# The second attention laid out one pair per turn on all engines

**Profile.** One profiled execution on the slowest core, in us unless ns is written; L12 is line 12 of the kernel. 1 busy time (PEld: TensorE's weight loads), 2 busy tenths in 40 slices (PEclk: granted clock), 3 DMA queues, 4 the chain that ended last, 5 costly groups with the idle time before them and its releaser, 6 DMA issues.

```text
span 352.3 us, 8257 instructions
## 1 busy us (share of the span) xinstructions
PE 264.8 (75%) x2762; PEld 223.2 (63%) x2762; DVE 259.0 (74%) x684; ACT 174.1 (49%) x383; POOL 179.5 (51%) x234
## 2 busy tenths in 40 slices
PE   5688578887787969959999999723754576587954
PEld 4587455665566948839999987422533355487854
DVE  5899769999998387524666755665766766999992
ACT  3668466666662051225666644403322236568761
POOL 2545727898875017187776705476755345430000
PEclk9989969999999566978999999955555559999998
DMA  7115300103101100012443451111110000000001
GB/s 250 52 32 197 159 2 4 60 3 87 31 0 33 32 1 0 0 32 67 107 106 96 98 72 40 37 30 40 45 30 22 16 2 0 2 1 31 17 31 45
DMA packets 14145, 16.78 MB, mean 48 GB/s; under 512 B 2288, under 2 KB 11504, under 8 KB 13984
## 3 DMA queue, kind: packets, MB, share of 16 engines
q1 hardware_dynamic: 11840, 11.72, 10.7%
q0 software_dynamic: 2272, 4.66, 6.1%
HBM read 11.72 MB, written 4.65 MB: 46 GB/s over the span
## 4 chain that ended last, share of the span: by engine, by line
DVE 39%; PE 22%; issue 19%; POOL 12%; DMA 4%; ACT 2%; DVEq 0%; SPq 0%; POOLq 0%; ACTq 0%
POOL arena_f L1766 5%; DVE arena_f L1232 5%; DVE xn L1164 4%; POOL arena_f L1774 4%; DVE rowmax L1222 4%; DVE arena_f L1608 3%; DMA arena_f<-xn_rows,ids 3%; DVE arena_f L1627 2%; PE ps L455 2%; DVE moments L1148 2%; POOL rstd L1676 2%; PE ps L578 2%; DVE arena_f L1598 2%; PE ps L442 2%; DVE xT_lo L1169 2%
## 5 line engine op out<-in xcount | busy, mean ns | idle before, releaser
L1766 POOL DMA_INDIRECT arena_f<-xn_rows,ids x39 | 37.1, 950 | 13.4 <-issue 13.4
L1774 POOL DMA_INDIRECT arena_f<-y_rows,slot_u x32 | 31.7, 992 | 20.1 <-DMA y_rows<-arena_f 11.4
L1676 POOL TENSOR_TENSOR rstd<-veps,minus_half 128x2 f32<-128x2 f32 x32 | 22.9, 715 | 29.9 <-DVE veps L1157 26.9
L1169 DVE TENSOR_TENSOR xT_lo<-ps,xT_hi 128x128 fp32r<-128x128 f32 (+1 forms) x63 | 21.5, 342 | 15.4 <-ACT xT_hi L974 7.1
L336 PE MATMUL ps<-xT_hi,w_hi 128*128 128x256 f32 x48 | 15.9, 332 | 13.1 <-issue 7.5
L1164 DVE TENSOR_SCALAR xn<-x,mv,rstd 128x128 f32<-128x128 f32 x32 | 16.1, 571 | 11.2 <-POOL rstd L1676 10.9
L629 PE MATMUL ps<-down_x,arena_f 128*128 x156 | 23.9, 275 | 0.1
L1427 DVE TENSOR_TENSOR arena_f<-arena_f,ps 128x176 f32<-128x176 f32 x39 | 13.2, 338 | 13.5 <-ACT arena_f L980 10.1
L909 ACT ACTIVATE arena_f<-arena_f 128x1024 f32<-128x1024 f32 x16 | 16.9, 1057 | 12.1 <-DVE arena_f L1232 12.1
L904 ACT COPY arena_f<-ps 128x512 f32<-128x512 f32 x32 | 17.4, 589 | 10.4 <-PE ps L455 10.4
L1222 DVE TENSOR_REDUCE rowmax<-ps 128x8 f32<-128x512 f32 x32 | 20.5, 682 | 1.4 <-PE ps L442 1.4
(11 more groups left out here) (204 smaller groups left out, 925.1 us busy)
## 6 DMA issues: line engine op xcount, KB each, us to landing
y_rows<-arena_f SPq DMA_DIRECT2D x39, 64.0 KB
arena_f<-in_moe SPq DMA_DIRECT2D x4, 496.0 KB, 3.9
down_x<-in_down SPq DMA_DIRECT2D x1, 1408.0 KB, 7.9
arena_f<-in_ctx SPq DMA_DIRECT2D x8, 128.0 KB, 2.3
xn_rows<-xn_all SPq DMA_DIRECT2D x4, 256.0 KB, 3.3
out<-x SPq DMA_DIRECT2D x8, 128.0 KB, 1.9
x<-in_x SPq DMA_DIRECT2D x1, 768.0 KB, 6.2
arena_f<-xn_rows,ids POOLq DMA_INDIRECT x39
```

The source lines that it names most:

```text
L1169: return dve.tensor_tensor(out, src, high.bitcast(F32), ALU.subtract).then_inc(S[done], 1)
L1676: pool.tensor_tensor(rstd[:, cols], veps[:, cols], minus_half[:], ALU.pow).then_inc(S[f"rstd{norm}"], 1)
L1766: pool.indirect_dma_start(xg[:, b % 4], None, xn_d, bass.IndirectOffsetOnAxis(ap=ids[:, b:b + 1], axis=0)).then_inc(S[f"xg_in{b % 4}"], 16)
L1774: pool.indirect_dma_start(y_g[:, j], None, y_d, bass.IndirectOffsetOnAxis(ap=slot_u[:, j:j + 1], axis=0)).then_inc(S[f"yg_in{g % 2}"], 16)
```

**Starting point.**

| | us |
|---|---|
| time, median of 3 (lowest to highest) | 353.19 (351.79 to 354.33) |
| the profiled execution, its own time | 354.3 |
| its span | 352.3 |
| VectorE busy | 259.0 (74%) |
| TensorE busy (matmuls) | 264.8 (75%) |
| GpSimd busy | 179.5 (51%) |
| ScalarE busy | 174.1 (49%) |
| gathers of the experts' rows (L1774), 32 | 31.7, mean 0.992 |
| powers (L1676), 32 | 22.9, mean 0.715 |
| start of the second pair's normalisation (L1164) | 236.46 |
| start of the eighth pair's normalisation | 280.93 |
| one `add_v` with its moments, from 265.83 to the end of its variance at 267.70 | 1.87 |
| a turn of a pair on TensorE (L710) or of its probabilities (L736), at the clock of this stretch | 0.69 each |
| the first knots of the feed-forward (L1598) | 294.62 |

**Computes.**

```
x = x + L0_xattn(layernorm(x), ctx)          # 16 heads, block pattern
x = x + L0_ffn(layernorm(x))                 # top 2 of 8 experts, plus a shared expert
# the stretch of the change:
q = layernorm(x) @ Wq.T + bq;  k = ctx @ Wk.T + bk;  v = ctx @ Wv.T + bv
x = x + softmax(q @ k.T) @ v                 # within each sequence of 64
# and after it:
h = round(layernorm(x) @ w1 + b1, 2**-8)
x = x + round(round(gelu_pwl(h)) @ w2 + b2)
```

**Patch.** TensorE, ScalarE and VectorE get the same order: turn g takes pair g through normalisation, turn, projection, scores and exponentials, and finishes pair g-1 in the gaps. VectorE combines pair g+1 in turn g, and combines pair 0 already before the last products of the shared expert. GpSimd raises one power (norm 2) behind each pair's gathers; the powers of the last norm are raised together for pairs 0 to 5, and singly for pairs 6 and 7. The fourth block of the shared expert's results goes to bank 6 of the accumulator memory instead of bank 1.

```diff
-Y_BANK = (7, 7, 4, 1)
+Y_BANK = (7, 7, 4, 6)
...
-        minus_half = sb("minus_half", [P, 2])
+        minus_half = sb("minus_half", [P, NT])
...
 # TensorE
-            def attend1(g, s, _):
-                if inside(g + 1, NPAIR):
-                    scores1(g + 1, 1 - s)
-                if inside(g, NPAIR):
-                    p1_turn(g, s)
-
-                if inside(g, NPAIR):
-                    values1(g, s)
-                if inside(g + 3, NPAIR):
-                    q1_turn(g + 3, 1 - s)
-                if inside(g + 3, NPAIR):
-                    q1_proj(g + 3, 1 - s)
+            def attend1(g):
+                q1_turn(g, g % 2)
+                if g >= 1:
+                    p1_turn(g - 1, 1 - g % 2)
+                    values1(g - 1, 1 - g % 2)
+                q1_proj(g, g % 2)
+                scores1(g, g % 2)
...
-            q1_turn(0, 0)
             y_back(3)
-            q1_proj(0, 0)
-            pe.wait_ge(S["sh_added"], NQ)
-            q1_turn(1, 1)
-            scores1(0, 0)
-            q1_proj(1, 1)
-            q1_turn(2, 0)
-            q1_proj(2, 0)
-            for g in range(NPAIR - 2):
-                attend1(g, g % 2, g // 2)
+            for g in range(NPAIR):
+                attend1(g)
...
             ff_turn(0)
-            scores1(NPAIR - 1, 1)
-            p1_turn(NPAIR - 2, 0)
+            p1_turn(NPAIR - 1, 1)
             keep_warm(4, 1)
-            values1(NPAIR - 2, 0)
             ff_up(0)
-            p1_turn(NPAIR - 1, 1)
+            values1(NPAIR - 1, 1)
             ff_turn(1)
-            values1(NPAIR - 1, 1)
...
 # ScalarE
+            def attend1(g):
+                q1_high(g, g % 2)
+                if g >= 1:
+                    keep_p1T(g - 1, 1 - g % 2)
+                q1_keep(g, g % 2)
+                if g == NPAIR - 1:
+                    ff_high(0)
+                exps1(g, g % 2)
...
 # VectorE
+                if n == NCH - 2:
+                    combine(0)
...
-            def attend1(g, s, _):
-                if inside(g + 3, NPAIR):
-                    combine(g + 3)
-                if inside(g + 1, NPAIR):
-                    diffs1(g + 1, 1 - s)
-                if inside(g, NPAIR):
-                    sums1(g, s)
-                if inside(g + 3, NPAIR):
-                    normal1(g + 3, 1 - s)
-                if inside(g - 1, NPAIR):
-                    add_v(g - 1, 1 - s)
-                if inside(g + 3, NPAIR):
-                    q1_low(g + 3, 1 - s)
+            def attend1(g, s):
+                normal1(g, s)
+                if g == 0:
+                    add_shared(3)
+                else:
+                    sums1(g - 1, 1 - s)
+                q1_low(g, s)
+                if g >= 1:
+                    add_v(g - 1, 1 - s)
+                if g + 1 < NPAIR:
+                    combine(g + 1)
+                diffs1(g, s)
...
             ff_low(0)
-            attend1(NPAIR - 2, 0, NPAIR // 2 - 1)
-            attend1(NPAIR - 1, 1, NPAIR // 2 - 1)
+            sums1(NPAIR - 1, 1)
             ff_knots(0)
             ff_low(1)
-            attend1(NPAIR, 0, NPAIR // 2)
+            add_v(NPAIR - 1, 1)
...
 # GpSimd
-            for g in range(NPAIR + 1):
-                if g < NPAIR:
-                    gather_rows(g)
-                if g >= 1:
-                    rstds(g - 1, 2)
-                if g >= 5:
-                    rstds(g - 5, 3)
+            gather_rows(0)
+            for g in range(1, NPAIR):
+                gather_rows(g)
+                rstds(g - 1, 2)
+            rstds(NPAIR - 1, 2)
+            rstds(0, 3, NPAIR - 2)
```

More of the change, by code:

```diff
@@ L732, in p1_turn @@
                 pe.wait_ge(S["aexp_done"], g + 1)
+                if g == 0:
+                    pe.wait_ge(S["sh_added"], 3)
                 if after(g, 1):
@@ L740, in values1 @@
                 pe.wait_ge(S["apT_kept"], g + 1)
+                if g == 1:
+                    pe.wait_ge(S["sh_added"], NQ)
                 if after(g, 2):
@@ L1041, in keep_p1T @@
                 act.copy(p1T[:, s].rearrange("p t k -> p (t k)"), ps[:, 4, 0:PW]).then_inc(S["apT_kept"], 1)
-            def attend1(g, s, _):
-                if inside(g, NPAIR):
-                    keep_p1T(g, s)
-                if inside(g + 1, NPAIR):
-                    exps1(g + 1, 1 - s)
-                if inside(g + 3, NPAIR):
-                    q1_high(g + 3, 1 - s)
-                    q1_keep(g + 3, 1 - s)
-            keep_y(NQ - 1)
[L1054 to L1062, removed]
+            def attend1(g):
[6 more added lines that the diff above has]
+                exps1(g, g % 2)
+            keep_y(NQ - 1)
             def ff_high(k):
@@ L1103, in ff_oq @@
                 act.copy(oq_i[:, k % 2, 0:n], ps[:, 4 + k % 2, 0:n]).then_inc(S["oq_ready"], 1)
-            ff_high(0)
-            keep_p1T(NPAIR - 2, 0)
-            exps1(NPAIR - 1, 1)
+            for g in range(NPAIR):
+                attend1(g)
+            keep_p1T(NPAIR - 1, 1)
             ff_n(0)
             ff_high(1)
-            keep_p1T(NPAIR - 1, 1)
             ff_gelu(0)
@@ L1565, in normal1 @@
                 normalise(g, s, "axn_ready", "rstd2")
-            combine(0)
             add_shared(2)
[L1570 to L1581, removed]
+            for g in range(NPAIR):
+                attend1(g, g % 2)
             def ff_low(k):
@@ L1665, in _, with rstds @@
             pool.wait_ge(S["consts_set"], 1)
-            def rstds(g, norm):
-                cols = bass.ds(g * 2, 2)
+            def rstds(g, norm, n=1):
+                cols = bass.ds(g * 2, 2 * n)
                 if norm < 2:
@@ L1674, in rstds @@
                                        ALU.mult).then_inc(S[f"veps{norm}"], 1)
-                hold(pool, f"veps{norm}", g + 1)
-                pool.tensor_tensor(rstd[:, cols], veps[:, cols], minus_half[:], ALU.pow).then_inc(S[f"rstd{norm}"], 1)
+                hold(pool, f"veps{norm}", g + n)
+                pool.tensor_tensor(rstd[:, cols], veps[:, cols], minus_half[:, 0:2 * n], ALU.pow).then_inc(S[f"rstd{norm}"], n)
             def context_low(g, s):
@@ L1822, in _ @@
             feed(1)
-            rstds(NPAIR - 4, 3)
-            rstds(NPAIR - 3, 3)
+            rstds(NPAIR - 2, 3)
             feed(2)
-            rstds(NPAIR - 2, 3)
-            feed(3)
             rstds(NPAIR - 1, 3)
-            for g in range(4, NPAIR):
+            for g in range(3, NPAIR):
                 feed(g)
```

**Forecast.** The prediction took a serial chain across all engines as the bound: six turns of 9.0 us put the eighth normalisation 10.3 us later; with a shorter way to the feed-forward, net about 9 us, so 362 us, range 356.5 to 366.

**Outcome.** Run time went up by 3.1%.

The kernel after takes 363.84 us in the median of four runs (362.08 to 365.50), against 352.92 us for the kernel before in the same comparison: a ratio of 1.0307, with a 95% interval from 1.0245 to 1.0369. It is slower by 10.9 us. An execution that took over 1.5% longer than the fastest of the same kernel is left out of its median and named beside it. The profiled execution took 363.57 us, its span is 361.2 us.

What follows compares the result with a forecast made beforehand.

Steps and rivals of the forecast that it cites:

- The length of a turn: Pairs between last expert chunk and feed-forward: the new order makes each turn serial, 9.0 us a pair against 7.4 before.
- 3.1 to the start of `add_v`: VectorE after normalising pair g: waits for pair's turn 0.69, probabilities' turn 0.69, copy 0.37, values 1.23; about 3.1 us with hand-overs.
- The place of the eighth normalisation: VectorE: second normalisation near 237.2, then six turns of 9.0 put the eighth at 291.2 against 280.93, 10.3 us later.
- the gain of 0.8 us: Combine(0) ahead of the shared expert's last products: first normalisation about 0.8 us earlier, but the last chunk held up.
- The way into the feed-forward: From eighth normalisation to the feed-forward's first knots: 12.3 us against 13.7, with one add_v less standing before it.
- The six powers raised together: GpSimd's single long power for the last norm: expected to be hidden behind the scores of pair 7.
- the forecast of 9: Whole kernel: net slowdown of about 9 us, from the later eighth normalisation and the shorter way to the feed-forward.
- The other way: If the evener order brought TensorE to full clock: 1.2 us a pair less, period 7.8, time near 352 us.
- taking a power out of GpSimd's loop: GpSimd in the new order: gathers (5.0 us) fit beside the 9.0 us turn, so the power removed buys nothing.

**Why the prediction was right.**

**The main cause.** The forecast was 362 us, with a range from 356.5 to 366, and 363.84 came. The kernel became slower because the new order on VectorE makes each turn of a pair one serial chain: VectorE takes `add_v` of the pair before first, which waits for the values from TensorE, and only then `combine` of the next pair, whose power the next normalisation waits for. With these two steps exchanged on VectorE, and nothing else, the kernel took 352.5 us instead of 363.8, as much as the kernel before (353.6 in the same comparison), and the turn fell from 9.0 to 7.1 us. That shows what VectorE's order costs beside TensorE's new order; it does not show that only VectorE could mend it. TensorE, too, turned the probabilities of g-1 only behind pair g: their exponentials ended at 263.68, and their turn began at 264.65. An exchange of these two on TensorE was not run.

**The length of a turn.** The prediction added up 0.60 for the normalisation, 3.1 to the start of `add_v`, 1.87, 2.52 and 0.9: 9.0 us. The trace after shows turns of 8.94 to 9.29 us, 9.03 in the mean. The sum held because its terms were durations of the same stretch at the same clock, and because it asked at each step what VectorE's program puts next, not what it has to do in all. That it held to 0.1 us was in part luck: in the turn from 263.51 the stretch to the start of `add_v` took 2.9 us and not 3.1, since the turn of the probabilities added 0.44 us to the chain and not its full 0.69, while `combine` with its moments took 2.60 and not 2.52 and the power with the hand-overs on both sides 1.0 and not 0.9. The Trainium skill, in "TensorE: Matmul & The Clock Gate", section "Architectural detail: the array is 16× 32×32, not 1× 128×128", says that the vector engine is a strict FIFO. The trace agrees: in each turn VectorE stood idle for 1.2 us before `add_v`, though `combine` behind it could have run: with the two exchanged, it ran beside the values.

**The place of the eighth normalisation.** It was put at 291.2 us, 10.3 later than before, and came at 290.49, 9.6 later. The second one was put at 237.2 and came at 236.28. Combining pair 0 early did hold up the last chunk of the shared expert (its low part came at 228.16 instead of 226.43), and the first normalisation began at 229.81 instead of 230.59. So the gain of 0.8 us was as forecast. The second normalisation came 0.9 us sooner than forecast, and it moves from trace to trace: in that of the kernel with the exchange on VectorE, whose program is the same up to there, it came at 237.32. The granted clock from 225 to 235 us was 0.93 in the first trace and 0.65 in the second, and the last four matmuls of the shared expert on the chain took 0.64 and 1.10 us. The forecast of 237.2 lies within that spread; the 0.7 us between 10.3 and 9.6 are these 0.9 less the 0.2 by which the six turns were longer than forecast.

**The way into the feed-forward.** Its first knots were counted 12.3 us behind the eighth normalisation and came 12.9 us behind it. The six powers raised together took 2.27 us and were hidden, as forecast: the first feed-forward pair was ready at 295.55, just before the scores of the last pair, which stood ahead of it on TensorE, ended at 295.85. With GpSimd's old order put back into the kernel after, the time was 364.4 us, no change.

**Left out of the sum.** The first two up-projections of the feed-forward ran almost wholly at half clock. The second took 3.7 us (305.31 to 308.97) instead of 2.1 before, so the first difference (L1608, after: L1576) came 10.4 us later and not 8.8. At the end about 1.5 us came back (49.1 us from that difference to the end against 50.6): the last two groups of eight matmuls on the chain took 0.94 and 0.96 us instead of 1.60 and 1.83, at a granted clock of 1.00 against 0.76 over the last 7 us. Neither term was in the sum, and that they cancelled in the traces is luck. The medians differ by 10.9 us and the spans by 8.9; the forecast of 9 lay between, and against the medians it was 1.9 us short.

**The other way.** The prediction named a full clock of TensorE as the way to a time near 352 us, by 1.2 us a turn. The clock stayed at 0.50 from 245 to 290 us, where TensorE was busy for 18.4 of 45 us. With idle matmuls in its gaps it rose in part of the turns, and a turn at full clock was 8.07 us against 8.95. This term was mis-sized: it is 0.9 us, made up of 0.25 in the turn (0.44 against 0.69 us), about 0.15 in that of the probabilities and 0.5 in the values (0.71 against 1.23). The Trainium skill, same page, section "What's actually happening", says that a clock gate sets the rate by how busy the engine has been. The traces agree in direction only: 0.50 with the gaps empty, between 0.56 and 0.95 by stretches of 10 us from 245 to 295 with the gaps filled; but the kernel before, busy for 26.9 of the same 45 us, stood at 0.50 as well. Even at full clock throughout, seven turns would return about 6 us, which is an estimate from these two turns; the exchange on VectorE returned 11.3 us at half clock.

**What the prediction did not say.** It held that taking a power out of GpSimd's loop buys nothing in the new order, which was right, and left the matter there. In the old order the like edit alone, with four powers of the last norm raised together behind the loop, brought 348.3 us, 5.3 us less than before, since two turns there were bound by GpSimd at 9.3 us and fell to 6.43. The change thus joined a gain of 5.3 us with a loss of 15.6 us. The exchange on VectorE gives back 11.3 of these; the 4.3 that remain match the turn, 7.16 us in the mean against 6.46 in the old order with that edit (six turns, 4.2 us). The trace of the kernel with the exchange shows in each of those turns a wait of 0.4 us for the turned pair, since only one short step stands between a normalisation and its low part, and one of 0.2 us for the exponentials; the old order has neither from 255 to 275 us. That remainder was read from the traces and not tested by a run of its own.

**What to carry to other kernels.**

When engines work in the order of their programs, write one turn of the loop as a list per engine and follow it step by step: the period is the longest way round, and it can be longer than the work of any engine (here 9.0 us, with VectorE busy for 5.6 and waiting for 2.4). A step that waits for another engine belongs behind the work that other engines are waiting for: an exchange of two calls was worth 11 us here. And when a change has two parts, try them apart, since a relief for one engine (5.3 us here) is worth nothing once another chain sets the pace.

**What the runs showed of the hardware.**

The time of the power on GpSimd grows with its columns: 0.70 us for two, 1.64 for eight (in the kernel with four powers raised together) and 2.27 for twelve (in the kernel after), so that six pairs raised together cost about half of six single ones (4.2 us). And 20 idle matmuls took 2.64 us at full clock and 4.64 at half, so filler sized for a gap at one level overruns it at the other.
